# A third product of key and value on GpSimd in the recurrence, with the spreads reordered

### Which function is being tuned?

```python
w = jnp.exp(-jnp.exp(w)).reshape(B, L, H, S)
r = (xr @ Wr.T).reshape(B, L, H, S)
k = (xk @ Wk.T).reshape(B, L, H, S)
v = (xv @ Wv.T).reshape(B, L, H, S)
g = jax.nn.silu(xg @ Wg.T)
def step(s, inp):
    k_l, v_l, w_l, r_l = inp
    a = k_l[..., :, None] * v_l[..., None, :]
    out = jnp.einsum('bhs,bhst->bht', r_l, faaaa * a + s)
    s_new = a + w_l[..., None] * s
    return (s_new, out)
_, outs = jax.lax.scan(step, s0, (k, v, w, r))   # over the 64 tokens
# group norm of outs over the 8 values of a head, times g, times Wo, residual;
# then layer norm and channel mixing
```

### What was edited?

Double step 3 joins those whose product with k is on GpSimd, and 6 takes the place of 5. TensorE's order of spreads is changed in its fifth to seventh places: 4, 6, 5 instead of 5, 4, 6. GpSimd gets the product of double step 3 between the product with r of double step 0 and the addition of the token to g; ScalarE gets its copy between the copy of r and the copy of k of tile 1.

```diff
@@ -999,8 +999,8 @@
-    KV_BY_POOL = (2, 5)
-    SPREADS = [0, 2, 1, 3, 5, 4, 6, 7]
+    KV_BY_POOL = (2, 3, 6)
+    SPREADS = [0, 2, 1, 3, 4, 6, 5, 7]
@@ -1081,10 +1081,11 @@
         add_token("r")
         products_with_k(2)
         products_with_r(0)
+        products_with_k(3)
         add_token("g")
         products_with_r(1)
         products_with_r(2)
-        products_with_k(5)
+        products_with_k(6)
         for d in range(3, NS - 1):
             products_with_r(d)
         last_product_with_r(0)
@@ -1358,12 +1359,13 @@
         decay(0)
         copy_spread(2)
         take("r", 0)
+        copy_spread(3)
         take("k", 1)
         take_high_v(1)
         decay(1)
         take("r", 1)
         take("v", 1)
-        copy_spread(5)
+        copy_spread(6)
         act.preload_act_table_set("silu_and_others")
         gate(0)
```

### What does the profiler show before the change?

How to read it: one execution, slowest core, us unless ns; L and a number is a source line. 1 busy time by engine, 2 the same in 40 slices (tenths; PEclk the granted TensorE clock), 3 DMA queues, 4 the chain that set the end, 5 groups by cost and what they waited for, 6 DMA issues and landing times.

```text
span 113.2 us, 2598 instructions; the slowest of 8 cores (110.6 to 113.2 us)
## 1 busy us (share of the span) xinstructions
PE 101.6 (90%) x910; PEld 71.0 (63%) x914; DVE 85.2 (75%) x210; ACT 70.1 (62%) x220; POOL 54.6 (48%) x104
## 2 busy tenths in 40 slices
PE   5898899999999998999995897999999998877990
PEld 2373867677775857577663654857787764533880
DVE  2254897969796988979688658693899999758652
ACT  4020498979879795999999415114627867634830
POOL 0003067994818378294889400044488998530000
PEclk9999999999999999999999999999999999999998
DMA  2885099985000000000000000000000000000002
GB/s 46 209 206 120 1 267 275 325 330 242 0 6 0 3 0 6 0 0 0 6 3 0 0 6 0 0 0 0 3 0 0 0 6 0 0 0 0 0 0 93
DMA packets 2028, 6.08 MB, mean 54 GB/s; under 512 B 480, under 2 KB 1504, under 8 KB 1888
## 3 DMA queue, kind: packets, MB, share of 16 engines
q1 hardware_dynamic: 1872, 5.66, 16.9%
q10 hardware_dynamic: 144, 0.26, 0.9%
HBM read 5.66 MB, written 0.26 MB: 52 GB/s over the span
## 4 chain that ended last, share of the span: by engine, by line
PE 35%; DVE 23%; ACT 14%; issue 10%; POOL 8%; DMA 6%; SPq 2%; DVEq 0%; ACTq 0%; POOLq 0%
ACT probs L668 10%; PE bank L875 7%; DMA params_sb<-params_dram 6%; PE bank L825 5%; POOL probs L432 4%; DVE s L1200 4%; PE bank L856 4%; PE bank L1427 3%; DVE neg_max L519 2%; DVE a L1180 2%; PE bank L249 2%; DVE xj L1139 2%; PE bank L795 2%; PE bank L1627 2%; PE bank L1634 2%
## 5 line engine op out<-in xcount | busy, mean ns | idle before, releaser
L432 POOL TENSOR_SCALAR probs<-probs,recip 128x256 f32<-128x256 f32 x63 | 29.3, 484 | 16.9 <-DVE recip L525 16.8
L668 ACT ACTIVATE probs<-bank,neg_max 128x256 f32<-128x256 f32 x64 | 29.6, 488 | 2.6 <-DVE neg_max L519 2.5
L825 PE MATMUL bank<-cd,qq 64*128 64x256 f32 x128 | 25.1, 386 | 1.1 <-ACT qq L676 0.7
L519 DVE TENSOR_REDUCE neg_max<-bank 128x2 f32<-128x512 f32 x32 | 21.1, 680 | 1.2 <-PE bank L825 0.6
L825 PEld LDWEIGHTS bank<-cd,qq 64*128 64x128 f32 x128 | 17.6, 187 | 2.4 <-ACT qq L676 1.1
L875 PE MATMUL bank<-pT,z 128*64 128x256 f32 x128 | 16.3, 388 | 1.7 <-DVE pT L557 1.2
L668 ACT ACTIVATION_READ_ACCUMULATOR probs<-bank,neg_max 128x1 f32 x64 | 14.1, 220 | 0.0
L875 PEld LDWEIGHTS bank<-pT,z 128*64 128x64 f32 x128 | 8.1, 136 | 8.6 <-ACT pT L694 4.1
L856 PEld LDWEIGHTS bank<-ident,probs 64*128 64x128 f32 x256 | 10.3, 138 | 4.4 <-ACT probs L668 2.5
L856 PE MATMUL bank<-ident,probs 64*128 64x64 f32 x256 | 11.7, 228 | 0.5 <-POOL probs L432 0.5
L147 PE MATMUL bank<-idle 128*128 128x512 bf16 x28 | 10.2, 494 | 1.8 <-DVE idle L470 1.2
(11 more groups left out here) (164 smaller groups left out, 175.2 us busy)
## 6 DMA issues: line engine op xcount, KB each, us to landing
params_sb<-params_dram SPq DMA_DIRECT2D x1, 3888.0 KB, 15.9
cd<-ctx_dram SPq DMA_DIRECT2D x2, 192.0 KB, 7.1
params_sb<-params_dram SPq DMA_DIRECT2D x1, 322.5 KB, 7.4
params_sb<-params_dram ACTq DMA_DIRECT2D x1, 257.0 KB, 3.8
X<-x_dram SPq DMA_DIRECT2D x2, 128.0 KB, 3.7
params_sb<-params_dram SPq DMA_DIRECT2D x1, 256.0 KB, 6.8
out_dram<-X SPq DMA_DIRECT2D x2, 128.0 KB, 1.7
cd<-ctx_dram SPq DMA_DIRECT2D x2, 64.0 KB, 4.2
```

The source lines that it names most:

```text
L432: nc.gpsimd.tensor_scalar(row, row, recip[:, s, n:n + 1], 1.0, ALU.mult, ALU.mult)\
L519: nc.vector.tensor_reduce(neg_max[:, s, 2 * h:2 * h + 2], shape3(scores(g, h)), mybir.AxisListType.X, ALU.max, negate=True).then_inc(max_r ...
L668: nc.scalar.activation(probs[:, s, h, q, :], scores(g, h)[:, q * C:(q + 1) * C], ACT.Exp, bias=neg_max[:, s, n:n + 1], accum_out=sums[:, s ...
L825: ins = nc.tensor.matmul(scores(g, h)[:, q * C:(q + 1) * C], qq[HALF[h], m, v, q * P:(q + 1) * P], cd[HALF[h], m, :], start=True, stop=True)
```

### How long did it take before?

| | before |
|---|---|
| time, median of 3 (range) | 116.27 us (115.25 to 116.43) |
| profiled execution: its time | 114.96 us |
| profiled execution: span of the slowest core | 113.2 us |
| VectorE busy | 85.2 us (75%) |
| GpSimd busy | 54.6 us (48%) |
| ScalarE busy | 70.1 us (62%) |
| TensorE matmul busy | 101.6 us (90%) |
| scans L1200 on VectorE | 7 x 1221 ns |
| products with r L1071 on GpSimd | 7 x 1334 ns |

### What happened to the run time?

Slower: a run takes 2.0% more time than it did.

The changed kernel takes 117.35 us (median of 4 executions, 116.74 to 118.08), the kernel before, with one more execution than the table had, 115.76 us (114.57 to 116.43), a difference of 1.59 us between the medians. The ratio is 1.020, 95% interval 1.015 to 1.026: the changed kernel is slower by 1.5 to 2.6%, and whether it is by more than 2% stays open. Some executions, of any kernel, are some per cent slower than the fastest of it, often with a lower granted clock on some cores; the ratios leave them out and the medians do not, so a ratio is not the quotient of two medians.

What follows compares the result with a forecast made beforehand. VectorE and GpSimd were taken to run almost without pause between 80 and 97 us. GpSimd's 1.26 + 2.2 - 1.36 = +2.1 us, less 0.2 to 0.3 absorbed, gave +1.85, 118.1 us; 8 in 10 between 117.0 and 119.2.

Steps and rivals of the forecast that it cites:

- The stall: GpSimd before the added product with k: idle 2.2 us, from 83.22 to about 85.45 us, until spread 3 is copied.
- The added work of 1.26 us: GpSimd's added product with k, 1.26 us, would alone fill its 1.36 us of pauses, nearly even.
- GpSimd's lateness at that last full product: GpSimd's last full product with r: 1.26 + 2.2 - 1.36 = +2.1 us, its end moving from 95.10 to about 97.2.
- What happens at the end: TensorE's last gathers and the gate's product need GpSimd; 0.2 to 0.3 us absorbed where VectorE and ScalarE had ended last.
- VectorE held by the ring of s: VectorE's scans in the middle of the recurrence: held about 1 us, so they wait less than GpSimd is late.
- The rival way out: GpSimd: five products 0.15 us shorter, pause 1.5 us, early copy: under 0.7 us lost, about 116.9 us; within 1% 0.19.

### Why was the prediction right in its sum and wrong in two of its terms?

The forecast was 118.1 us, slower by 1.85 us than 116.27. Measured were 117.35 us against 115.76, slower by 1.59 us between the medians, with a ratio of 1.020 (1.015 to 1.026). In the traces the recurrence is 2.01 us longer: 20.77 us instead of 18.76, counted on each core from the start of GpSimd's product with k of double step 2 to VectorE's first addition of the residual. The figures for the recurrence below are of this stretch.

The main cause is the place of the added GpSimd product. It needs a spread that TensorE makes only behind two projections, and GpSimd, which works in program order, stands still for 2.28 us in front of it and holds back everything behind it. This is shown twice. With the product moved behind the next product with r, at the same work on every engine, the recurrence was only 0.50 us longer than before. With the product left where it is and the spread made ahead of the projections, the stall was 0.51 us and the recurrence 0.58 us longer. Some 1.4 to 1.5 of the 2.0 us are this stall; the remaining 0.5 to 0.6 us stay when 1.26 us of work go to GpSimd without a long stall, with double step 6 in place of 5 and the new order of spreads still in.

Point by point:

- The stall, forecast at 2.2 us from the end of the last spread matmul, one copy and a hand-over: 2.28 us. Right.
- The added work of 1.26 us, which was to fill 1.36 us of pauses: right. Behind the added product GpSimd had no pause until the last full product with r.
- GpSimd's lateness at that last full product, forecast at 1.26 + 2.2 - 1.36 = 2.1 us: it was 1.59 us, 0.5 us less. The sum was off in two quantities. GpSimd's busy time was taken as unchanged, but the seven full products with r took 1334 ns each before and 1299 ns after, 0.24 us less in all. Of this 0.15 us is one product: before, it was issued while VectorE ran the product uk (k times a parameter times r, both operands in SBUF) and took 1.42 us; in the changed kernel uk fell into GpSimd's stall, and that product took 1.27 us. The pauses before, which went away, were larger than 1.36 us by 0.17 us of waits that the joined rows of the timeline hide (86.07 to 86.16 and 91.92 to 92.00 us). The rest is in the records themselves: products back to back start about 0.04 us before the record of the one ahead ends, so fewer pauses also mean more such overlaps.
- What happens at the end, forecast as 0.2 to 0.3 us of the delay absorbed: this step failed, in sign. Nothing was absorbed, and GpSimd's product of the last double step came 0.4 us later than its lateness at the last full product explains (2.02 against 1.59 us). The forecast followed GpSimd's order and left out TensorE's. There the gathers that wait for GpSimd stand ahead of spread 7 and of a sum that VectorE needs; VectorE waited 0.83 us for that sum. With those gathers moved behind the two, 0.56 us came back.
- VectorE held by the ring of s (the three buffers that a product with r must read before a scan fills them again) in the middle: it waited 0.68 us there for GpSimd's product with r (forecast about 1 us), and 0.36 us for the product with k itself. Right in kind.
- The rival way out, five products at 1.23 instead of 1.40 us, 0.75 us in all, and an early copy: it came in part. The products became 0.24 us shorter in all, and the copy came no sooner than forecast. The 1.40 us is half of a joined row: its 2.79 us are one product of 1.42 and one of 1.28 us with 0.09 us between them. Nor is one VectorE product with k fewer the reason for the shorter one, but where uk falls, as told above.

The two misses, -0.5 us and +0.7 us, nearly cancel; that the sum was near is luck in these two terms. That ScalarE's copies of k and of the high part of v, 1.8 and 1.2 us later in the changed kernel, cost something was tried and is not so: with those copies back at their old time the recurrence had the same 20.77 us.

Left open is how the last 0.5 to 0.6 us divides. With the product moved there are a wait of VectorE for the product with k (0.92 us), a longer uk (0.66 us) and a wait of GpSimd for a scan (0.78 us), and they were not taken apart. With the spread made early, GpSimd was only 0.12 to 0.16 us late at its last full product on five of the eight cores, and the rest came through TensorE's queue, where VectorE waited 0.84 us. Nor was double step 6 in place of 5, with the new order of spreads, run by itself, so its share is not known.

### What carries over to other kernels?

Pauses of an engine that add up to the work one wants to move are not yet room for it: ask when the moved work's input exists, and put it in the queue no sooner than that. An engine in program order passes a wait on to everything behind it, and the next engine's queue can pass it on to work that had nothing to do with it; so follow each delayed product into the queue of its consumer and see what stands behind the wait there. Where slowest-core times scatter by 1%, measure a change between two events of the same core, around the code that it touches.

### What did the runs show of the hardware?

VectorE's product uk of tile 1 (k times a parameter times r), with both operands in SBUF, waits for GpSimd's running instruction, and the wait shows as a longer duration and not as idle time. It took 0.48 us before the change, 1.15 us after it, and 1.46 us when it was put 0.3 us earlier, ending at the same moment, 0.29 us behind the end of GpSimd's instruction. With the product of double step 3 back on VectorE and GpSimd's wait kept, it took 1.55 us: it began 0.05 us before the end of one GpSimd product (90.73 against 90.78 us) and waited out the next, ending at 92.28 us, 0.27 us behind that one's end (92.01 us). The order can turn on little: with the spread of double step 3 made early, the same program had a uk of 0.47 or 0.48 us on five cores and of 1.60 or 1.61 us on three, and on those three GpSimd then waited 0.78 or 0.79 us for the scan behind it and the recurrence was 0.2 us longer.

It goes both ways: the GpSimd product issued while uk was running took 1.45 us in the changed kernel and 1.52 us before, where its neighbours took 1.27. The operation own, which has an operand in PSUM and stands beside uk in VectorE's order, took 0.40 to 0.42 us in all of them.

The Trainium skill, page "SBUF — State Buffer", section "Who interferes with whom", says that a DVE (VectorE) instruction with two SBUF inputs contends with a GpSimd instruction that reads SBUF, that the shared port pair is an exclusive lock, and that issue order decides which of the two blocks. These runs agree, by the 1.15, 1.46 and 1.55 us above.

In the changed kernel itself the 0.67 us by which uk grew should have moved nothing at the end, as VectorE waited 0.83 us for TensorE behind it. With uk moved, and what follows it 0.3 us later, that wait fell to 0.50 us and the recurrence was 20.78 us against 20.77.
